# A DLRM tower with field-pair products: slots cut the other way, one dense unit a tile later

## What was changed

The slots are cut the other way: a cross slot now holds two new fields with eight old ones, as a turned slot does, so both need one stack of new fields at a time. `ORDER` names for each word the old group, and the kinds are placed anew. In tile 0 the gathers signal stack by stack (`gathered_0`), the transposes of groups 1 to 3 go stack by stack (`UNITS`), each placed one step before the slot that needs it, and SP's loads of `K_T` follow the stacks three ahead (`K_LEAD`). `zT` is kept twice, and the fourth `l1` unit moves from step 25 of the tile after a pair to step 2 of the tile after that; `z` moves from step 8 to 6, a transpose from -1 to -2, the second `l1` unit from 18 to 17, `l3` from 22 to 23. The bursts stand five steps behind instead of three. `SPLIT` is empty, so its code is not reached. The columns of the pair matrices and the rows of `W_top1` follow the slots' new order, outside the kernel.

The diff, cut to its core:

```diff
-SUM_LAG = 3
+SUM_LAG = 5
 ORDER = ("first second",
-         "turned turned first turned second turned",
-         "cross turned first turned cross turned cross turned second cross",
-         "cross turned cross cross turned first cross cross turned cross cross turned second cross")
+         "turned0 cross0 turned0 cross0 first second",
+         "turned0 cross1 turned1 cross0 turned0 cross1 cross1 cross0 first second",
+         "cross0 turned1 cross2 turned0 cross1 turned2 cross0 turned1 turned2 cross0 turned1 turned2 first second")
-TR_STEP = (-4, -1, 4, 15)
-TR_STEP_0 = (-1, 1, 4, 15)
-Z_STEP = 8
-MLP_STEP = {("l1", 0): (1, 11), ("l1", 1): (1, 18), ("l1", 2): (1, 21), ("l1", 3): (1, 25),
-            ("l2", 0): (2, 11), ("l2", 1): (2, 18), ("l3", 0): (2, 22)}
-BEFORE_LAST_STEP = MLP_STEP | {("l2", 0): (2, 1), ("l2", 1): (2, 6), ("l3", 0): (2, 11)}
+SPLIT = {}
+DVE_SHARE = {16: 7, 12: 5}
+K_LEAD = 3
+TR_STEP = (-4, -2, 4, 15)
+Z_STEP = 6
+MLP_STEP = {("l1", 0): (1, 11), ("l1", 1): (1, 17), ("l1", 2): (1, 21), ("l1", 3): (2, 2),
+            ("l2", 0): (2, 11), ("l2", 1): (2, 18), ("l3", 0): (2, 23)}
+BEFORE_LAST_STEP = MLP_STEP | {("l1", 3): (1, 29), ("l2", 0): (2, 1), ("l2", 1): (2, 6), ("l3", 0): (2, 11)}
...
+                kind, g, a = word[:-1], int(word[-1]), n // h
+                new, old = f[2 * a:2 * a + 2], [GF * g + x for x in range(GF)]
+                n += 1
+                if kind == "cross":
+                    slots.append(((kind, g, h, a), [[(new[x], j) for j in old] for x in (0, 1)]))
+                else:
+                    slots.append(((kind, g, h, a), [[(i, j) for i in old[x::2] for j in new] for x in (0, 1)]))
...
+    STACKS = GROUPS * GS
+    UNITS = [[range(0, GS), *(range(x, x + 1) for x in range(GS, STACKS))]]
+    UNITS += [[range(GS * g, GS * g + GS) for g in range(GROUPS)]] * (TILES - 1)
...
+    for n, unit in enumerate(UNITS[0]):
+        g, a = unit[0] // GS, unit[0] % GS
+        uses.append((first_right[g] + g * a - 1, "tr", 0, n))
...
-        zT = sb("zT", [P, KC, 2 * P], F32)
+        zT = sb("zT", [P, 2, KC, 2 * P], F32)
...
-            for s in range(first_right[1]):
+            for s in range(NS):
+                stack = GS * SLOTS[s][0][2] + SLOTS[s][0][3] - K_LEAD
+                if SLOTS[s][0][2] > 0 and (stack < 0 or SLOTS[s][0][2:] != SLOTS[s - 1][0][2:]):
+                    sp.wait_ge(gathered_0[max(0, stack)], 16 * 2)
                 load_k(s)
-            for g in range(1, GROUPS):
-                sp.wait_ge(gathered[0][g - 1], 16 * GF)
-                for s in range(first_right[g], last_right[g] + 1):
-                    load_k(s)
...
-                ).then_inc(gathered[u][g], 16)
+                ).then_inc(gathered[u][g] if t else gathered_0[f // 2], 16)
...
+            def transpose_unit(t, n):
+                unit = UNITS[t][n]
+                if t > 0:
+                    pe.wait_ge(gathered[t % 2][n], 16 * GF * ((t + 1) // 2))
+                for at, x in enumerate(unit):
+                    f = 2 * x
+                    if t == 0:
+                        pe.wait_ge(gathered_0[x], 16 * 2)
+                    last = nc.tensor.transpose(psE[:, at * P:(at + 1) * P], E[:, t % 2, f:f + 2, :].rearrange("p f h -> p (f h)"), ident[:, :])
```

More of the change, by code:

```diff
@@ L52, in plan @@
         f = [GF * h + x for x in range(GF)]
[L53 to L64, removed]
+        n = 0
+        for word in ORDER[h].split():
+            if word[:-1] in ("cross", "turned"):
+                kind, g, a = word[:-1], int(word[-1]), n // h
[5 more added lines that the diff above has]
+                    slots.append(((kind, g, h, a), [[(i, j) for i in old[x::2] for j in new] for x in (0, 1)]))
+            elif word == "first":
+                slots.append(((word, h, h, GS - 1),
                               [[(f[x], j) for j in f[2:8]] + [(f[4 + x], j) for j in f[6:8]] for x in (0, 1)]))
             else:
-                slots.append(((kind, h, h, None),
+                slots.append(((word, h, h, GS - 1),
                               [[(f[2], j) for j in f[4:8]] + [(f[0], f[1]), (f[4], f[5])],
                                [(f[3], j) for j in f[4:8]] + [(f[3], f[2]), (f[7], f[6])]]))
-        assert not cross and not turned
     return slots
@@ L140, in dlrm_tower, with unit_of @@
     evac_at = {NS * t + TURNED[-1] + SUM_LAG: t for t in range(TILES - 1)}
+    STACKS = GROUPS * GS
+    UNITS = [[range(0, GS), *(range(x, x + 1) for x in range(GS, STACKS))]]
+    UNITS += [[range(GS * g, GS * g + GS) for g in range(GROUPS)]] * (TILES - 1)
+    def unit_of(t, stack):
+        return next(n for n, unit in enumerate(UNITS[t]) if stack in unit)
     uses = []
-    for t in range(TILES):
+    for n, unit in enumerate(UNITS[0]):
+        g, a = unit[0] // GS, unit[0] % GS
+        uses.append((first_right[g] + g * a - 1, "tr", 0, n))
+    for t in range(1, TILES):
         for g in range(GROUPS):
-            uses.append((NS * t + (TR_STEP if t else TR_STEP_0)[g], "tr", t, g))
-        if t < TILES - 1:
-            uses.append((NS * (t + 1) + Z_STEP, "z", t, 0))
+            uses.append((NS * t + TR_STEP[g], "tr", t, g))
+    for t in range(TILES - 1):
+        uses.append((NS * (t + 1) + Z_STEP, "z", t, 0))
     for x, tiles in enumerate(MLPS[:-1]):
@@ L155, in dlrm_tower @@
     ordinal = {use[1:]: n for n, use in enumerate(uses)}
-    uses_at = {}
+    for x, tiles in enumerate(MLPS[:-1]):
+        order = [ordinal["z", t, 0] for t in tiles] + [ordinal["l1", x, m] for m in range(M1)]
+        order += [ordinal["l2", x, m] for m in range(M2)] + [ordinal["l3", x, 0]]
+        assert order == sorted(order) and (x == 0 or ordinal["l2", x - 1, M2 - 1] < ordinal["l1", x, 0])
+    uses_at, first_parts_at = {}, {}
     for n, (at, *use) in enumerate(uses):
         uses_at.setdefault(at, []).append((n, *use))
+        if use[0] in SPLIT:
+            assert uses[n - 1][0] <= at - SPLIT_STEPS
+            first_parts_at.setdefault(at - SPLIT_STEPS, []).append((n, *use))
     ctx = ExitStack()
@@ L193, in dlrm_tower @@
         idx_rest = sem("idx_rest")
+        gathered_0 = [sem(f"gathered_0_{x}") for x in range(STACKS)]
         gathered = [[sem(f"gathered{u}_{g}") for g in range(GROUPS)] for u in range(2)]
@@ L216, in share @@
         def share(s):
-            return {16: 7, 12: 5}[SIZE[s]]
+            return DVE_SHARE[SIZE[s]]
         def k_cols(s):
@@ L395, in multiply @@
                     return
-                if s == first_upright[h]:
-                    dve.wait_ge(gathered[u][h], 16 * GF * (t // 2 + 1))
+                if s == first_own[h]:
+                    if t == 0:
+                        for x in range(GS * h, GS * h + GS):
+                            dve.wait_ge(gathered_0[x], 16 * 2)
+                    else:
+                        dve.wait_ge(gathered[u][h], 16 * GF * ((t + 1) // 2))
                 before = upright_at[t, s] - SHARED_RING + 1
@@ L534, in _ @@
                     use_bank(n, *use)
+                for n, *use in first_parts_at.get(at, []):
+                    begin_dense(n, *use)
                 if at in burst_at:
```

87 lines of the change are left out of this document (47 added, 40 removed).

## What the kernel has to compute

```python
e = jnp.stack([tbl_f[ids[:, f]] for f in range(32)], axis=1)   # (2048, 32, 64), fp32
p, q = e[:, ROW], e[:, COL]                 # the 496 pairs i < j of 32 fields
z = jnp.einsum('bne,hne,bnh->bn', p, kernel, q)   # kernel (64, 496, 64)
h = jnp.concatenate([z, dense_ctx], axis=1)       # (2048, 512)
h = jnp.maximum(h @ W_top1 + b_top1, 0.0)         # 512
h = jnp.maximum(h @ W_top2 + b_top2, 0.0)         # 256
y = h @ W_top3                                    # (2048, 1)
```

## Where the time went without the edit

| | |
|---|---|
| time, median of 3 runs | 839.43 us (838.61 to 839.77) |
| time of the profiled execution | 838.47 us |
| its span, first to last instruction | 836.7 us |
| mean granted TensorE clock | 0.988 of 2.4 GHz |
| busy: PE, DVE, ACT, POOL | 776.1, 735.4, 728.6, 488.3 us |
| first multiply on DVE | 18.39 us |
| last multiply of tile 15 starts | 818.08 us |

### One profiled run, no edit

How to read it: one execution, slowest core, us unless ns; L and a number is a source line. 1 busy time by engine, 2 the same in 40 slices (tenths; PEclk the granted TensorE clock), 3 DMA queues, 4 the chain that set the end, 5 groups by cost and what they waited for, 6 DMA issues and landing times.

```text
span 836.7 us, 22861 instructions
## 1 busy us (share of the span) xinstructions
PE 776.1 (93%) x7372; PEld 513.0 (61%) x7372; DVE 735.4 (88%) x963; ACT 728.6 (87%) x5664; POOL 488.3 (58%) x527
## 2 busy tenths in 40 slices
PE   2498989999999999999999999999999999999995
PEld 1455646666566656666576665666566665667664
DVE  1399999898998999899998989989898999989882
ACT  0389998898989999798988989889998989989794
POOL 7877776565665666556565666656565565653000
PEclk9699999999999999999999999999999999999998
DMA  4671111111111111111111111111111111100000
GB/s 116 208 237 29 29 27 27 20 25 22 25 22 22 26 22 25 22 22 26 23 26 20 23 25 24 24 20 26 22 25 25 20 25 23 26 20 16 1 2 0
DMA packets 27129, 28.62 MB, mean 34 GB/s; under 512 B 13562, under 2 KB 14595, under 8 KB 27011
## 3 DMA queue, kind: packets, MB, share of 16 engines
q0 software_dynamic: 16384, 16.81, 10.3%
q1 hardware_dynamic: 10626, 10.37, 4.0%
HBM read 27.14 MB, written 0.01 MB: 32 GB/s over the span
## 4 chain that ended last, share of the span: by engine, by line
PE 52%; DVE 22%; ACT 11%; issue 10%; POOL 3%; DMA 1%; DVEq 1%; POOLq 0%
PE T L511 17%; PE T L500 13%; PE psE L460 11%; ACT prod L343 10%; PE psZ L524 8%; DVE prod_t L392 7%; DVE z L423 5%; DVE prod L410 5%; POOL E L285 3%; DVE prod L415 2%; DVE prod L412 2%; PE psE L445 1%; DVE prod L416 1%; PE T L460 1%; PE psE L455 1%
## 5 line engine op out<-in xcount | busy, mean ns | idle before, releaser
L343 ACT ACTIVATE prod<-prod 128x64 f32<-128x64 f32 x2752 | 658.1, 245 | 8.8 <-DVE prod L410 4.9
L285 POOL DMA_INDIRECT E<-tbl,idx x512 | 483.1, 944 | 277.6 <-DVE prod_t L392 80.0
L343 ACT ACTIVATION_READ_ACCUMULATOR prod<-prod 128x1 f32 x2752 | 526.2, 191 | 0.0
L511 PE MATMUL T<-kst,eT 64*128 64x512 f32 (+5 forms) x1920 | 330.4, 459 | 23.7 <-DVE prod L410 9.1
L392 DVE TENSOR_TENSOR prod_t<-T,eT 128x1024 f32<-128x1024 f32 x192 | 233.1, 1214 | 51.5 <-PE T L500 51.5
L410 DVE TENSOR_TENSOR prod<-T,E 128x1024 f32<-128x1024 f32 x192 | 230.4, 1213 | 14.9 <-PE T L511 14.6
L511 PEld LDWEIGHTS T<-kst,eT 64*128 64x128 f32 x1920 | 170.6, 188 | 101.4 <-issue 56.8
L500 PEld LDWEIGHTS T<-eT,kst 64*128 64x128 f32 x3072 | 192.1, 189 | 61.1 <-issue 37.4
L500 PE MATMUL T<-eT,kst 64*128 64x128 f32 x3072 | 223.3, 285 | 1.3 <-DVE prod_t L392 1.1
L423 DVE TENSOR_REDUCE z<-prod 128x7 f32<-128x448 f32 (+1 forms) x320 | 185.7, 580 | 0.0
L524 PE MATMUL psZ<-prod_t,ones 128*32 128x256 f32 x1536 | 102.8, 385 | 0.0
(11 more groups left out here) (29 smaller groups left out, 127.7 us busy)
## 6 DMA issues: line engine op xcount, KB each, us to landing
E<-tbl,idx POOLq DMA_INDIRECT x512, 2.4
kst<-K_T SPq DMA_DIRECT2D x28, 256.0 KB, 5.2
w<-W_top SPq DMA_DIRECT2D x1, 1280.0 KB
kst<-K_T SPq DMA_DIRECT2D x4, 192.0 KB, 5.1
w<-W_top SPq DMA_DIRECT2D x1, 512.0 KB
z<-dense_ctx SPq DMA_DIRECT2D x16, 8.0 KB
idx<-ids SPq DMA_DIRECT2D x1, 240.0 KB, 6.2
y_out_dram<-y SPq DMA_DIRECT2D x7, 1.0 KB
```

The lines of the kernel that those rows point to most:

```text
L285: nc.gpsimd.indirect_dma_start(out=E[:, u, f, :], out_offset=None, in_=tables[f], in_offset=bass.IndirectOffsetOnAxis(ap=idx[:, t, f:f + 1 ...
L343: last = nc.scalar.activation(x, x, ACT.Copy, accum_out=z[:, t % 2, Z_AT[s] + m:Z_AT[s] + m + 1])
L511: last = nc.tensor.matmul(T[:, s_ring(t, s), x * BANK + m * D:x * BANK + (m + w) * D], eT[rows, t % 2, i // 2, :], kst[rows, at + m * D:at ...
```

## Measured

Faster: a run takes 3.1% less time than it did.

The changed kernel takes 813.33 us, median of 4 runs (811.49 to 813.81), against 839.48 us (838.61 to 839.77, 4 runs) for the kernel before: ratio 0.9686, interval [0.9669, 0.9703]. The forecast was 814.6. The profiled execution of the changed kernel took 811.49, with a span of 809.4; the spans of the other three are about 2 us longer.

A forecast was written before the change was run, and what follows sets the result against it. PE was taken to set even tiles and share odd ones with DVE; gains 17.7 (pairs) + 0.7 (tile 14) + 6.0 (start) + 0.4 (end) = 24.8 gave 813.7 profiled, 814.6 median; range 808 to 824, 8 in 10 807 to 831.

The forecast's parts named there:

- The steady tiles: Tiles 2 to 13: a pair falls from 98.55 to 95.6 us, six pairs gain 17.7, ends 12.3 and 22.5.
- the ring: PE may start a slot once the multiply three before is done; odd tiles wait 0.9 us at steps 22 and 23.
- PE's work without dense units: PE's time per steady tile apart from l1, l2, l3: 49.72 - 4 x 2.36 = 40.3 us, some 0.4 of it restarts.
- The lag: Bursts five steps behind their slots instead of three: priced at nothing; an extra burst wait would hold PE about 1 us.
- The start: Tile 0 stack by stack: tile 1 starts 6.0 us earlier than 79.2, range 3 to 7.
- The four waits priced at 4.4: Tile 0, before steps 14, 18, 21, 27: evacuations behind ACT's reductions cost 0.7 + 0.6 + 1.6 + 1.5 us.
- the walk: Stepping through the new slot order with priced durations; for tile 0 it put tile 1's start at 73.1 us.
- The ends: Tile 14 gains 0.7 us, tile 15 stays 52.7 give or take 1, the last reduction's wait gains 0.4.
- Rival 1: Steady tiles: PE's headroom is real, pairs stay at 98.55, gain 6.4 alone, 833 us; chance 0.14.
- Rival 2: Tile 0: the start gives nothing, evacuations behind ACT and the low clock use up all 6, 820.6 us; chance 0.12.
- Rival 3: Six upright slots, steps 13 to 18: ACT late, DVE stops for prod buffers, up to 857 us; chance 0.06.
- Rival 4: Steady tiles without ring waits: 94.8 us a pair, start gain 7.0, 809 us; chance 0.06.

The follow-up runs named there:

- the better version: Changed kernel with tile 0's single transposes of groups 2 and 3 two steps earlier and the last tile's l1 units behind steps 13, 17, 19, 22: 806.12 us.

## Afterwards

### Why the prediction was right, point by point

**The steady tiles: more than forecast, 23.9 against 17.7 and above the upper end of 22.5, for reasons partly wrong.** PE does set both tiles. The odd tile came out as walked, at the place and price named: 47.77 against 48.0, step 3 waits 1.52, PE meets the ring at steps 22 and 23 for 0.89. The even tile took 46.79 against 47.5, and the pair 94.56 where the prediction said that it can't be under 94.8. The term that was mis-sized is PE's work without dense units: 40.3 in the sum, 39.7 in the even tile (46.74 less three units of 2.36). By the prediction's own account 0.4 of the 40.3 were restarts of PE in the old order; in the new one PE idles 0.05 in the whole even tile, so they are gone, and so is the 0.1 added for the ring at steps 9 and 11. The plain sum of paces, 39.9, was only 0.2 too large; three upright slots in a row at 0.89 each instead of 0.96 make that much. The prediction's sum also credited the move with what the order does. By subtraction of one unit the move should have given the most; undone alone it is worth 0.83 a pair, and made alone in the old order it loses 1.8. The lag, priced at nothing, is worth 0.71.

**The start: mis-sized, 3.3 against 6.0 in the profiled run, near the low end of 3.** The evacuations behind ACT stood where they were expected: on DVE's timeline steps 10, 14 and 18 of tile 0 show

```profile
38.53 1.22 DVE L415 TENSOR_TENSOR prod_t<-T,eT 128x1024 f32<-128x1024 f32 x1 [2.05 <-PE T L543]
...
45.13 1.22 DVE L437 TENSOR_TENSOR prod<-T,E 128x1024 f32<-128x1024 f32 x1 [0.93 <-PE T L554]
...
53.16 1.23 DVE L437 TENSOR_TENSOR prod<-T,E 128x1024 f32<-128x1024 f32 x1 [1.45 <-PE T L554]
```

The four waits priced at 4.4 came to 4.0 (0.93, 1.45, 0.81, 0.85 at steps 14, 18, 21, 27). Tile 1 started at 75.88 where the walk had 73.1. Of these 2.8, 1.5 stand before step 11, which multiplied at 40.2 instead of 38.7; two further waits, 0.70 at step 29 and 0.53 at tile 1's first slot, less the 0.4, make 0.9; and DVE's work behind step 11 took 30.4 instead of 30.0. The low clock has a part in it. On PE's timeline the burst before step 10 took 1.87 to the next start (37.32) where it was priced at 1.00, and by stretch the granted clock read 0.50 of 2.4 GHz there:

```profile
35.45 1.94 PE L567 MATMUL psZ<-prod_t,ones 128*32 128x256 f32 x16
```

```profile
34.00:36.00 2.00, 2.00 (x13) 0.50 (x13) 2.00 (x3) 2.00 (x19) 1.76 (x3) 0.50 1.01 327
```

The evacuation that step 10 also needed had ended at 36.41, so about 0.8 of the 1.5 is the clock (an estimate). Most of the other waits go with the place of the transposes: one step earlier took some 5 us out between step 6 and tile 1.

In the typical run the start gave less than in the profiled one. By the medians the whole gain is 26.2. Tiles 1 to 15 give 24.0 of it in the profiled runs, and the pairs agree to 0.01 us in all traces whose steady tiles have the same program. That leaves about 2.2 for start and end together (an estimate), below the low end of 3. The other three runs of the changed kernel, 2 us longer than the profiled one, have no traces.

**The ends.** Tile 14 gained 1.15 against 0.7. Tile 15 lost 0.8, inside the give or take of 1: on PE's timeline it waits for ACT three times (the fourth row belongs to the end),

```profile
749.10 1.99 PE L491 MATMUL psE<-h1T,w 128*128 128x256 f32 x8 [0.80 <-ACT zT L344]
...
769.35 1.38 PE L491 MATMUL psE<-zT,w 128*128 128x128 f32 x10 [1.12 <-ACT h1T L348]
...
773.41 1.38 PE L491 MATMUL psE<-zT,w 128*128 128x128 f32 x10 [0.73 <-ACT h1T L348]
...
795.20 0.87 PE L486 MATMUL psE<-ident,z 128*128 128x128 f32 x3 [2.41 <-ACT prod L366]
```

and the spread units of the better version, which took 1.7 off the tile, show that the second and third were avoidable. The end gained nothing instead of 0.4: from the end of the last multiply to the end of the span it is 17.4 in both. The last row's wait fell from 4.74 to 2.41, but the last burst now stands in that gap, so `z`'s transpose starts only 0.3 sooner behind the last multiply, and the dense layers behind it took 0.3 more. That too differs between executions: the next row is the last `l1` of the changed kernel, the one below it the same work in the kernel with the unit put back, where the end took 16.3.

```profile
797.02 7.00 PE L491 MATMUL T<-zT,w 128*128 128x128 f32 x40 [0.95 <-ACT zT L358]
```

```profile
805.86 6.33 PE L491 MATMUL T<-zT,w 128*128 128x128 f32 x40 [0.95 <-ACT zT L358]
```

**The rivals.** Rival 1 (PE's headroom is real, 98.55 stays) fell: with less matmul work the pair shortens by 1.68. The Trainium skill, Perfetto Trace Analysis, section Identifying the Most-Contended Engine, would have called PE a third free by its weight loads; in these runs the starts on PE's timeline told the bound, and the trace does not agree with that reading. (The section sets MFU, the share of peak FLOPs, beside the weight loads; it was not worked out here.) Rival 2 (nothing from the start) is not what the profiled run shows, but it is not excluded: in three of the four executions of the changed tile 0 tile 1 starts at 79.10 to 80.04, against 79.20 before. Rival 3 (ACT late behind six uprights) was not met, but its margin is one buffer. Its 10.3 for DVE over the six slots is 9.7 by the prediction's own durations, so ACT falls 3.5 behind there and not 3; the forecast doesn't use it. Rival 4's 94.8 a pair came about although the ring waits it excluded are there. The sum was right within 1.3 of the median, and 2.2 above the profiled execution (813.7 against 811.49), because a steady part 6.2 too small stood against a start 2.7, ends 0.7 and a tile 1 0.3 too large. That closeness is partly luck: errors of either sign cancelled.

### What to carry to other kernels

When three engines are within a few per cent of each other, levelling the work of one over the stages pays only if the order leaves the others room to follow: run the move in the old order and the order without the move before crediting either. Price an operation by its pace behind each kind of neighbour, not by one row, and don't carry idle time of the old order over into the new one's sum. Judge a start by more than one execution. An evacuation that stands in its engine's queue behind long work is paid by whoever needs it, so place its source a step ahead.

### What the runs showed of the hardware

PE's pace in tile 0 differs between executions of the same instructions. The first turned slot (step 2) on PE's timeline of the changed kernel, and below it that slot and a later one in the kernel with the unit put back, whose program for tile 0 is the same:

```profile
20.92 1.16 PE L543 MATMUL T<-eT,kst 64*128 64x128 f32 x16 [0.46 <-ACT eT L340]
```

```profile
20.97 2.08 PE L543 MATMUL T<-eT,kst 64*128 64x128 f32 x16 [0.46 <-ACT eT L340]
...
59.51 2.08 PE L543 MATMUL T<-eT,kst 64*128 64x128 f32 x16 [2.98 <-issue]
```

In the second kernel slots 0 to 7 all took the long time; in the first only slots 0 and 1 did, 3.58 together against 1.88 in a later tile. Tile 1 started at 80.04 instead of 75.88. Two others with that program for tile 0, the run with less work on PE and the one with the unit five steps later, started it at 79.10 and 79.14; there the granted clock read 0.50 from 24 to 32 us, as the long slots would have it. In the second kernel the column explains only part. By stretch (columns as above) it reads 0.50 at 60 to 64 us, 1.2 of 2.4 GHz, after the wait of 2.98, but 1.00 from 20 to 40, where most slots took the long time too:

```profile
20.00:40.00 20.00, 17.20 (x107) 10.80 (x108) 13.38 (x18) 13.90 (x109) 15.85 (x19) 1.00 0.89 262
60.00:64.00 4.00, 4.00 (x30) 3.03 (x29) 2.38 (x3) 1.55 (x14) 2.83 (x4) 0.50 0.15 29
```

So early in a span the column can read full while the durations are those of half speed, here up to 35 us; what decides it, with the same 0.46 us of idle time ahead of step 2, no run here shows. For a start, one profiled execution is a sample: 4 us lay between them.
